# Three bursts of attention scores folded once on GpSimd, with new instruction orders on every engine

**Trace summary.** One profiled execution on the slowest core, in us unless ns is written; L12 is line 12 of the kernel. 1 busy time (PEld: TensorE's weight loads), 2 busy tenths in 40 slices (PEclk: granted clock), 3 DMA queues, 4 the chain that ended last, 5 costly groups with the idle time before them and its releaser, 6 DMA issues.

```text
span 88.7 us, 2380 instructions; the slowest of 8 cores (86.0 to 88.7 us)
## 1 busy us (share of the span) xinstructions
PE 79.2 (89%) x732; PEld 67.6 (76%) x732; DVE 64.6 (73%) x293; ACT 63.6 (72%) x239; POOL 60.4 (68%) x77
## 2 busy tenths in 40 slices
PE   5995999999999999999999999985999999999200
PEld 5973877778988978877887899866998998979000
DVE  0045568917968995678999799289999999899440
ACT  5307455999799999999988984887269598215330
POOL 3000007999976999956998199823989989888840
PEclk9999999999999999999999999999999999999965
DMA  0999999999820006456533453100343312022324
GB/s 5 249 198 287 237 334 234 304 326 346 306 87 0 7 7 237 125 140 171 196 90 96 153 124 85 44 0 0 95 137 110 89 39 89 11 89 89 114 88 152
DMA packets 11297, 12.17 MB, mean 137 GB/s; under 512 B 1812, under 2 KB 8980, under 8 KB 11284
## 3 DMA queue, kind: packets, MB, share of 16 engines
q1 hardware_dynamic: 11284, 12.01, 45.4%
HBM read 9.04 MB, written 2.97 MB: 135 GB/s over the span
## 4 chain that ended last, share of the span: by engine, by line
POOL 37%; ACT 19%; PE 17%; issue 15%; DMA 6%; SPq 1%; POOLq 1%; DVE 1%; ACTq 0%
ACT probs L685 12%; POOL folded L335 9%; DMA neg_scores<-x_turned 6%; POOL xT_lo L367 6%; PE ps_proj L462 5%; POOL rstd L378 5%; POOL xb L325 5%; POOL folded L340 4%; POOL z L387 3%; PE ps_scores L511 2%; POOL shift L382 2%; POOL w_lo L362 2%; ACT probsT L694 2%; PE ps_proj L448 2%; PE ps_o L462 2%
## 5 line engine op out<-in xcount | busy, mean ns | idle before, releaser
L685 ACT ACTIVATE probs<-neg_scores,neg_max 128x128 f32<-128x128 f32 x96 | 37.1, 391 | 1.6 <-DVE neg_max L830 1.5
L830 DVE CUSTOM_DVE_ANT_0 neg_scores<-ps_scores,adj_sb 128x128 f32<-128x128 f32 x96 | 21.2, 285 | 4.8 <-PE ps_scores L511 3.7
L448 PE MATMUL ps_proj<-w_hi,xT_hi 128*128 128x384 f32 x48 | 17.4, 363 | 1.4 <-POOL xT_lo L367 1.4
L685 ACT ACTIVATION_READ_ACCUMULATOR probs<-neg_scores,neg_max 128x1 f32 x96 | 18.3, 190 | 0.0
L694 ACT ACTIVATE probsT<-ps_probsT 128x512 f32<-128x512 f32 x19 | 11.2, 588 | 8.2 <-PE ps_probsT L523 8.1
L335 POOL TENSOR_TENSOR folded<-neg_scores 128x512 f32<-128x512 f32 x12 | 15.5, 1296 | 1.9 <-DVE neg_max L830 1.8
L450 PE MATMUL ps_proj<-w_lo,xT_hi 128*128 128x384 f32 x48 | 16.2, 337 | 0.0
L449 PE MATMUL ps_proj<-w_hi,xT_lo 128*128 128x384 f32 x48 | 16.1, 335 | 0.0
L523 PE MATMUL ps_probsT<-ident,probs 128*128 128x128 f32 x76 | 11.7, 276 | 0.0
L448 PEld LDWEIGHTS ps_proj<-w_hi,xT_hi 128*128 128x128 f32 x48 | 9.0, 188 | 2.2 <-DVE v_sb L814 1.6
L523 PEld LDWEIGHTS ps_probsT<-ident,probs 128*128 128x128 f32 x76 | 8.9, 140 | 2.1 <-issue 0.9
(11 more groups left out here) (79 smaller groups left out, 148.1 us busy)
## 6 DMA issues: line engine op xcount, KB each, us to landing
xb<-x_rows SPq DMA_DIRECT2D x2, 768.0 KB, 15.6
out<-z SPq DMA_DIRECT2D x8, 192.0 KB, 1.9
blocks_rest<-blocks SPq DMA_DIRECT2D x5, 256.0 KB, 2.2
probsT<-blocks_rest SPq DMA_DIRECT2D x20, 64.0 KB, 2.1
weightT<-weight_rest SPq DMA_DIRECT2D x20, 64.0 KB, 2.2
neg_scores<-x_turned SPq DMA_DIRECT2D x3, 256.0 KB, 5.3
neg_scores<-w_qk SPq DMA_DIRECT2D x6, 128.0 KB, 5.3
x_raw<-x_turned SPq DMA_DIRECT2D x1, 768.0 KB, 11.7
```

The costliest lines, as they stand in the source:

```text
L448: pe.matmul(dst, lhs_hi(c), rhs_hi(c), start=(c == 0), stop=False)
L685: ex = act.activation(of_head(probs[:, s % PROBS, :, :], s, j), scored, ACT.Exp, bias=neg_max[n][:, h:h + 1], scale=-1.0, accum_out=prob_s ...
L830: op = dve.tensor_tensor_reduce(neg_scores[n][:, h, :], ps_scores[j][:, i * N:(i + 1) * N], adj_sb[:, G, :], -2.0, NEG_INIT, ALU.add, ALU.min,
```

**Timings so far.**

| | before |
|---|---|
| median of 3 runs | 90.84 us (90.64 to 90.95) |
| the profiled execution's own time | 90.46 us |
| span of its slowest core | 88.7 us |
| TensorE busy | 79.2 us (89%) |
| VectorE busy | 64.6 us (73%) |
| ScalarE busy | 63.6 us (72%) |
| GpSimd busy | 60.4 us (68%) |
| end of the last matmul | 82.53 us |
| one VectorE sum of twice folded scores (128x512) | 0.68 us |
| chain that ended last | GpSimd 37%, ScalarE 19%, TensorE 17%, issue 15% |

**Computes.**

```python
q = (x @ Wq.T).reshape(b, n, 12, 32)          # x: 64 x 128 x 384, adj: 64 x 128 x 128
k = (x @ Wk.T).reshape(b, n, 12, 32)
v = (x @ Wv.T + bv).reshape(b, n, 12, 32)
scores = einsum('bqhd,bkhd->bhqk', q, k) * 384 ** -0.5 + (adj + adj)[:, None]
row_nonzero = any(scores != 0, axis=-1, keepdims=True)
p = nan_to_num(softmax(where(row_nonzero, scores, -inf)))
out = einsum('bhqk,bkhd->bqhd', p, v).reshape(b, n, 384)
x = layernorm(x + out @ Wo.T + bo)
```

**Modification.** For bursts 0 to 2 GpSimd makes only the first fold, and VectorE sums 64 columns a head in place of 32. The buffer of the first fold is single, so a fold of bursts 1 to 3 now waits for VectorE's sum of the burst before. The lists of all engines are reordered. GpSimd's is shown below, and of the others the stretches that differ most.

```diff
...
+    FOLDED_ONCE = 3
...
                 if folds == 1:
                     pool.wait_ge(w_third_split, 1)
                 pool.wait_ge(biased, HALF * folds)
-                if folds > 2:
-                    pool.wait_ge(quartered, folds - 2)
+                if 0 < b <= FOLDED_ONCE:
+                    pool.wait_ge(sum_done, b)
+                elif b:
+                    pool.wait_ge(quartered, folds - 2 - 2 * FOLDED_ONCE)
                 pool.tensor_tensor(half[:, heads], neg_scores[b % 2][:, heads, 0:N // 2],
                                    neg_scores[b % 2][:, heads, N // 2:N], ALU.add).then_inc(halved, 1)
+                if b < FOLDED_ONCE:
+                    return
                 pool.wait_ge(halved, folds)
-                if b >= 2:
+                if b >= FOLDED_ONCE + 2:
                     pool.wait_ge(sum_done, b - 1)
                 pool.tensor_tensor(quarter[b % 2][:, heads], half[:, heads, 0:N // 4], half[:, heads, N // 4:N // 2],
                                    ALU.add).then_inc(quartered, 1)
...
             w_third_low()
             fold_scores(0, 0)
+            fold_scores(0, 1)
             wv_low()
-            fold_scores(0, 1)
             split_x1(0)
+            split_x1(1)
             fold_scores(1, 0)
-            split_x1(1)
-            split_x1(2)
             fold_scores(1, 1)
             add_bo(0)
+            split_x1(2)
             add_bo(1)
+            add_bo(2)
+            add_bo(3)
             fold_scores(2, 0)
-            add_bo(2)
             fold_scores(2, 1)
             wo_low()
+            add_bo(4)
+            add_bo(5)
+            fold_scores(3, 0)
             low_heads(0)
-            fold_scores(3, 0)
             fold_scores(3, 1)
             low_heads(1)
-            add_bo(3)
             fold_scores(4, 0)
             fold_scores(4, 1)
             low_heads(2)
             fold_scores(5, 0)
-            add_bo(4)
             normalise(0)
-            add_bo(5)
             fold_scores(5, 1)
             low_heads(3)
             normalise(1)
...
             normalise(2)
             normalise(3)
             normalise(4)
+            add_bo(7)
             normalise(5)
-            add_bo(7)
             normalise(6)
             normalise(7)
...
             project_k(0, 2)
             turn_probs(1)
             project_v(0)
+            project_v(1)
+            project_v(2)
             turn_probs(2)
             scores(2)
-            project_v(1)
             turn_probs(3)
-            project_v(2)
             project_q(1, 0)
+            project_v(3)
             turn_probs(5)
             project_k(1, 0)
             turn_probs(7)
-            project_v(3)
-            scores(3)
             project_k(1, 1)
             burst_times_v(0)
+            scores(3)
+            project_q(1, 1)
             turn_probs(9)
             project_k(1, 2)
+            project_q(1, 2)
             turn_probs(11)
-            project_q(1, 1)
-            project_q(1, 2)
             burst_times_v(1)
             scores(4)
+            project_v(4)
...
             keep_q(0, 0)
-            w_high_part(1, 2)
             w_third_high()
             exponentials(0)
             keep_q(0, 1)
+            exponentials(1)
             wv_high_parts()
-            exponentials(1)
+            keep_q(0, 2)
+            exponentials(2)
             copy_probs(0)
             x1_high_part(0)
-            keep_q(0, 2)
-            exponentials(2)
-            copy_probs(1)
+            x1_high_part(1)
...
             def find_zero_rows(b):
                 n = b % 2
-                dve.wait_ge(quartered, 2 * (b + 1))
+                if b < FOLDED_ONCE:
+                    dve.wait_ge(halved, 2 * (b + 1))
+                else:
+                    dve.wait_ge(quartered, 2 * (b + 1 - FOLDED_ONCE))
                 if b:
                     dve.wait_ge(nonzero_done, b)
-                dve.tensor_reduce(score_sum[:, :], quarter[n], AX.X, ALU.add).then_inc(sum_done, 1)
+                folds = half if b < FOLDED_ONCE else quarter[n]
+                dve.tensor_reduce(score_sum[:, :], folds, AX.X, ALU.add).then_inc(sum_done, 1)
                 dve.wait_ge(sum_done, b + 1)
...
             w_low(1, 1)
             w_low(1, 2)
+            keep_k(0, 0)
             add_bias(0)
             add_bias(1)
             add_bias(2)
             keep_k(0, 1)
             add_bias(3)
             add_bias(4)
+            find_zero_rows(0)
             add_bias(5)
+            keep_k(0, 2)
             add_bias(6)
+            keep_v(0)
             add_bias(7)
-            keep_k(0, 2)
-            find_zero_rows(0)
-            keep_v(0)
+            head_weights(0)
+            keep_v(1)
+            keep_v(2)
+            find_zero_rows(1)
+            add_bias(8)
             turn_blocks(4)
-            add_bias(8)
             add_bias(9)
-            keep_v(1)
             add_bias(10)
-            keep_v(2)
-            head_weights(0)
-            turn_blocks(6)
-            find_zero_rows(1)
+            keep_v(3)
             add_bias(11)
             keep_k(1, 0)
             head_weights(1)
+            turn_blocks(6)
             turn_blocks(8)
-            add_bias(12)
-            keep_v(3)
-            turn_blocks(10)
             keep_k(1, 1)
             weigh_heads(0)
+            add_bias(12)
             add_bias(13)
             find_zero_rows(2)
+            turn_blocks(10)
+            add_bias(14)
+            head_weights(2)
+            add_bias(15)
             keep_k(1, 2)
-            add_bias(14)
-            add_bias(15)
-            head_weights(2)
-            turn_blocks(12)
             weigh_heads(1)
...
```

More of the change, by code:

```diff
@@ L49, in graph_attention_layernorm @@
     stages = [("q", 0, 1), ("k", 0, 1), ("q", 0, 2), ("k", 0, 2), ("v", 0), ("v", 1), ("v", 2), ("q", 1, 0),
-              ("k", 1, 0), ("v", 3), ("k", 1, 1), ("k", 1, 2), ("q", 1, 1), ("q", 1, 2), ("v", 4), ("v", 5),
+              ("v", 3), ("k", 1, 0), ("k", 1, 1), ("q", 1, 1), ("k", 1, 2), ("q", 1, 2), ("v", 4), ("v", 5),
               ("v", 6), ("out", 0), ("v", 7), ("out", 1), ("out", 2), ("out", 3), ("out", 4), ("out", 5), ("out", 6),
@@ L286, in _ @@
             load_xb(1)
+            save_blocks(0)
             save_weights(0)
-            save_blocks(0)
+            spread_weights(0)
+            save_weights(1)
+            place_blocks(0)
             save_blocks(1)
-            place_blocks(0)
-            spread_weights(0)
             place_blocks(1)
-            save_weights(1)
             save_blocks(2)
+            spread_weights(1)
             save_blocks(3)
             place_blocks(2)
-            spread_weights(1)
+            place_blocks(3)
+            save_weights(2)
+            spread_weights(2)
             save_blocks(4)
-            save_weights(2)
-            place_blocks(3)
-            spread_weights(2)
+            place_blocks(4)
             save_weights(3)
-            place_blocks(4)
             spread_weights(3)
             save_weights(4)
+            spread_weights(4)
             store(0)
-            spread_weights(4)
             store(1)
@@ L606, in _ @@
             turn_probs(7)
-            project_v(3)
-            scores(3)
             project_k(1, 1)
             burst_times_v(0)
+            scores(3)
+            project_q(1, 1)
             turn_probs(9)
             project_k(1, 2)
+            project_q(1, 2)
             turn_probs(11)
-            project_q(1, 1)
-            project_q(1, 2)
             burst_times_v(1)
             scores(4)
+            project_v(4)
             turn_probs(13)
-            project_v(4)
+            burst_times_v(2)
             turn_probs(14)
@@ L622, in _ @@
             turn_probs(15)
-            burst_times_v(2)
             scores(5)
+            project_v(6)
             turn_probs(16)
-            project_v(6)
             project_out(0)
@@ L633, in _ @@
             burst_times_v(3)
+            project_out(2)
             turn_probs(20)
-            project_out(2)
+            burst_times_v(4)
             turn_probs(21)
-            burst_times_v(4)
             project_out(3)
@@ L644, in _ @@
             project_out(5)
+            turn_last_weights(1)
             last_times_v(1)
-            turn_last_weights(1)
             project_out(6)
@@ L730, in _ @@
             w_high_part(1, 1)
+            w_high_part(1, 2)
             keep_q(0, 0)
-            w_high_part(1, 2)
             w_third_high()
@@ L735, in _ @@
             keep_q(0, 1)
+            exponentials(1)
             wv_high_parts()
-            exponentials(1)
+            keep_q(0, 2)
+            exponentials(2)
             copy_probs(0)
             x1_high_part(0)
-            keep_q(0, 2)
-            exponentials(2)
-            copy_probs(1)
+            x1_high_part(1)
             exponentials(3)
             exponentials(4)
-            x1_high_part(1)
+            copy_probs(1)
```

(39 more changed lines are left out.)

**Predicted.** The prediction took the matrix engine as the bound from about 41 us, with GpSimd a second bound at the end. Terms of -0.9 and -0.3 us made -1.2 us, so 89.6 us, between 88.5 and 91.2.

**Effect.** The edit cost 4.9% of the run time.

The kernel became slower: 95.16 us median of 5 runs (94.5 to 95.84) against 90.84 us (90.64 to 91.06) before, a ratio of 1.049 with a 95% interval of 1.044 to 1.054. Some executions of these kernels take longer than the rest, up to 10% where cores show a granted clock near 0.83 (three of the four with every burst folded twice, at 98.85 to 100.41 us); ratios and intervals leave such executions out and medians do not, so a ratio need not be the quotient of two medians.

The account below looks back on a forecast made before the run.

Parts of the forecast that it names:

- What the change removes and adds: Removes six GpSimd folds, 4.4 us, freeing room for three bias additions of about 1.0 us; adds 2 us of VectorE sums.
- The rival named for the slower side: Between 20 and 30 us, ScalarE and matrix engine held up 1.5 us net of the tail: 91.6 us; slower had chance 0.25.
- the longer sums: VectorE sums twice the columns three times, some 0.65 us more each, 2 us in all, mostly falling into its waits.
- the second fold of three bursts is by itself worth nothing: GpSimd's 4.4 us of folds lie before about 45 us, where ScalarE's exponentials set the chain, so removal alone gains nothing.
- the last residual no longer waits for its bias addition, -0.9 us: At the kernel's end, the last residual's 1.1 us wait goes once its bias addition is done early: -0.9 us.
- 0.3 us come from TensorE's wait of 1.4 us at the first output projection: Before the first output projection, a quarter of the matrix engine's 1.4 us wait for GpSimd goes: -0.3 us.
- the 1.2 us forecast: Whole kernel: -0.9 us at the tail and -0.3 us at the first output projection, together -1.2 us, giving 89.6 us.

**Why the prediction was wrong.**

The main cause of the 4.3 us is the new order of SyncE's DMA issues beside the new orders of the other engines. It puts placements and spreads directly behind the saves whose landing they wait for, keeps one placement behind a save of weights that are not ready yet, and puts the third burst's weights behind two placements, so that blocks and weights reach TensorE and VectorE late: the third burst's weights were ready at 47.54 us and saved at 54.70. With four calls of that one list moved and every other part of the change kept, they were saved at 49.49 us, and the kernel took 0.992 times the time before (0.988 to 0.997) where the whole change took 1.049.

- **"What the change removes and adds": the step that failed.** The prediction counted GpSimd's folds, its bias additions and VectorE's sums, and left SyncE's reordered list out of the sum and out of the rivals. A hint was already in the kernel before: VectorE's largest wait on a transfer, 2.7 us for spread weights on the slowest core (1.1 us or less on the others), which the prediction mentions in passing. In the kernel after, SyncE stands still for 10.9 us on landings (2.7 before; 5.7 of the 10.9 lie ahead of 62 us), VectorE waits 3.3 to 6.8 us for spread weights on every core, and TensorE 0.9 to 2.6 us ahead of the third burst's product on every core. With the four calls moved these waits are at most 0.3 us, and 1.0 us on one core, 0.4 on another and none on six.
- **The rival named for the slower side was the wrong one.** It was the longer sums and VectorE's wait for a fold between 20 and 30 us, priced at 1.5 us net of the gain at the tail for 91.6 us; that sum does not come out, as 90.84 and 1.5 make 92.3, or 91.4 if the tail's 0.9 is still to be taken off, and it lay outside the stated range of 88.5 to 91.2. All new lists with every burst folded twice took 94.17 us, 1.051 times the time before on that chip, so the folds did not cost it; the landings on the chain that ended last lay between 38 and 62 us.
- **That the second fold of three bursts is by itself worth nothing: right as far as is known.** The single folds alone, all orders as before, took 1.011 times the time (0.999 to 1.022), so no gain, and perhaps a cost. The longer sums were well priced, 1.22 us against 0.68, 0.54 more each for an estimate of 0.65.
- **That the last residual no longer waits for its bias addition, -0.9 us: right in kind, but most of the size came from one core.** On the slowest core, from the last matmul's end to the start of the last normalisation it took 3.30 us before (82.53 to 85.83), 2.63 us after (87.24 to 89.87), and 2.37 us with SyncE's list fitted (83.13 to 85.50), 0.93 less than before. But on the other seven cores it took 2.74 to 2.77 us before, and the residual waited 0.5 us for its bias addition where the slowest core's waited 1.1. After the change all eight cores took 2.37 to 2.63 us, and 2.36 to 2.62 with the list fitted, so a core that is not held up otherwise gains 0.1 to 0.4 us. The last matmul had moved from 82.53 to 87.24 us, so the gain was lost in a larger loss.
- **That 0.3 us come from TensorE's wait of 1.4 us at the first output projection: an error of reading.** Of the eight cores of the execution before only the slowest, which the page of the profile shows, had that wait. With SyncE's list fitted, the whole change is worth 0.5 to 0.8%, 0.5 to 0.7 us, in place of the 1.2 us forecast, and that is hardly clear of the noise.

Not every core lost the same way. After the gap on the slowest core, with TensorE busy 0.16 of 2 us, its granted clock was 0.57 and 0.58 in the next two stretches of 2 us, which is the lower of its two levels (1.2 of 2.4 GHz) for most of that time, and the third burst's product took 1.93 us in place of 1.08. The other seven cores kept 1.00 from 56 to 60 us with gaps of 0.9 to 2.5 us, and had spans of 88.6 to 91.4 us (86.0 to 88.3 us on the cores other than the slowest in the kernel before). So the fallen clock came on top on the slowest core, and the others were late without it.

The Trainium skill's page "DMA: Bandwidth & Descriptors", under "Anatomy of one DMA — SWDGE (gpsimd) path", says that "any semaphore wait happens on the issuing sequencer before dispatch". The section is on transfers issued from GpSimd, and the trace agrees for SyncE: in the kernel after, SyncE had issued a save by 41.55 us and issued nothing else until 44.41, when the save had landed, though the third burst's first blocks, turned by 39.76 us, stood behind that wait.

It stays open which of the four moved calls matters most, the placements for TensorE or the weights for VectorE, since they were moved together. Nor is it shown that the orders of ScalarE and TensorE by themselves bring or cost anything.

**What to carry to other kernels.**

An engine that only issues transfers, as SyncE does here, has a list like any other: where a diff reorders it, follow each save, its landing and the issue that waits for it, and ask what stands behind that wait. Put other ready issues between a save and the issue that needs its landing, and refit this list whenever the engines that feed it are reordered; the old list in the new kernel cost 15.6%, the new list in the old kernel 2.2%, and a fitted list in the new kernel cost nothing (0.992 times the time before). Before a wait goes into a sum, see whether all cores have it: of the two that made up the forecast gain of 1.2 us, one was on one core of eight and the other was half as long on seven.

**What the runs showed of the hardware that was not expected.**

In the kernel after, a store of 256 KB of blocks to DRAM took 3.27 and 2.52 us from the start of its issue to its landing, of which the issue itself was 0.43 us; the median of the five such stores was 3.2 us, and 2.2 us in the kernel before. Gaps on TensorE of about the same length were followed by a granted clock of 0.57 on one core (after 2.58 us) and of 1.00 on another (after 2.50 us), in the same execution.
